# Causal masks of the transposed scores written into the buffers of both heads first, scores added to them

**Profiler page.** One profiled execution on the slowest core, in us unless ns is written; L12 is line 12 of the kernel. 1 busy time (PEld: TensorE's weight loads), 2 busy tenths in 40 slices (PEclk: granted clock), 3 DMA queues, 4 the chain that ended last, 5 costly groups with the idle time before them and its releaser, 6 DMA issues. The chain is left out here.

```text
span 3096.6 us, 49361 instructions
## 1 busy us (share of the span) xinstructions
PE 2754.1 (89%) x15616; PEld 1631.4 (53%) x15616; DVE 2261.9 (73%) x3851; ACT 1593.6 (51%) x2652; POOL 825.6 (27%) x735
## 2 busy tenths in 40 slices
PE   4888888887755799999999999999999987999998
PEld 2111111114533466566565665665665656888888
DVE  6999999996666788888888889888888752322222
ACT  2899999995311344444444444444444434444443
POOL 0000000003321544544544435445445320000000
PEclk7899999999887799999999999999999998999999
DMA  5311111100001000000000000000000001000000
GB/s 160 74 32 31 30 30 30 30 0 2 7 8 40 13 17 19 9 19 19 9 19 19 9 19 13 15 19 9 19 19 9 10 1 62 4 8 4 5 4 8
DMA packets 38906, 66.51 MB, mean 21 GB/s; under 512 B 4973, under 2 KB 23542, under 8 KB 38298
## 3 DMA queue, kind: packets, MB, share of 16 engines
q1 hardware_dynamic: 38810, 65.24, 7.5%
HBM read 37.70 MB, written 10.49 MB: 16 GB/s over the span
## 5 line engine op out<-in xcount | busy, mean ns | idle before, releaser
L357 DVE TENSOR_REDUCE s_neg_max<-s_scores 128x1 f32<-128x1024 f32 x512 | 597.5, 1214 | 35.4 <-PE s_scores L298 28.2
L382 ACT ACTIVATE s_exps<-s_scores,s_neg_max 128x1024 f32<-128x1024 f32 x512 | 569.7, 1115 | 58.2 <-DVE s_neg_max L357 54.3
L1274 DVE TENSOR_TENSOR s_exp_sum<-s_exp_sum,s_exps 128x512 f32<-128x512 f32 (+4 forms) x768 | 523.3, 724 | 19.0 <-PE s_outT L1084 14.8
L1173 ACT ACTIVATE s_exps<-s_scoresT 128x512 f32<-128x512 f32 (+3 forms) x640 | 287.1, 473 | 398.5 <-PE s_scoresT L1064 159.3
L298 PE MATMUL s_scores<-s_q_stack,s_k_stack 96*128 96x512 bf16 x1024 | 314.2, 393 | 86.3 <-ACT s_exps L382 49.8
L1232 DVE TENSOR_REDUCE s_max<-s_scores 128x1 f32<-128x132 f32 (+7 forms) x512 | 369.8, 750 | 25.9 <-PE s_scores L1038 20.2
L1063 PE MATMUL s_scoresT<-s_q,s_kHH 128*128 128x512 f32 (+3 forms) x768 | 339.8, 443 | 6.9 <-DMA s_q<-s_max_rows 1.7
L1520 ACT ACTIVATE s_hT<-s_ps_h,s_b 128x512 f32<-128x512 f32 x288 | 192.9, 691 | 225.1 <-PE s_ps_h L1453 224.3
L312 PE MATMUL s_post_acc<-s_exps,s_v_scaled 128*32 128x512 f32 x2048 | 275.9, 612 | 22.5 <-ACT post L372 21.8
L1607 DVE SCALAR_TENSOR_TENSOR s_acc<-s_ps_o,s_gates,s_acc 128x128 f32<-128x128 f32 x256 | 72.0, 344 | 304.1 <-PE s_ps_o L1466 304.1
L1084 PE MATMUL s_outT<-s_exps,s_v 128*64 128x512 f32 (+3 forms) x1280 | 293.6, 493 | 0.0
(11 more groups left out here) (198 smaller groups left out, 4684.0 us busy)
## 6 DMA issues: line engine op xcount, KB each, us to landing
s_h_batch<-hT SPq DMA_DIRECT2D x32, 512.0 KB, 3.3
s_q_stack<-q_parts SPq DMA_DIRECT2D x48, 192.0 KB
s_k_stack<-k_parts SPq DMA_DIRECT2D x48, 192.0 KB
s_w<-qkv_wT SPq DMA_DIRECT2D x32, 192.0 KB, 2.3
k_parts<-s_qk_parts SPq DMA_DIRECT2D x40, 128.0 KB, 2.4
q_parts<-s_qk_parts SPq DMA_DIRECT2D x24, 128.0 KB, 2.4
s_w<-w1T SPq DMA_DIRECT2D x1, 2304.0 KB, 9.0
s_w<-w2T SPq DMA_DIRECT2D x1, 2304.0 KB
```

Source lines behind the costliest of these rows:

```text
L357: nc.vector.tensor_reduce(nm[:, u % RING, h:h + 1], ps[n % RING][:], AX, ALU.max, negate=True).then_inc(max_ready, 1)
L382: nc.scalar.activation(e[:, u % RING, h, :], ps[n % RING][:], ACT.Exp, bias=nm[:, u % RING, h:h + 1], accum_out=den[:, u % RING, h:h + 1]) ...
L1173: nc.scalar.activation(out[:, 0:n_q], stp[r][:, 0:n_q], ACT.Exp, scale=SCALE).then_inc(st_free, 1)
L1274: nc.vector.tensor_tensor(esum[h][c][:, to], esum[h][c][:, to], e[h][RANK[m] % EB][:, of], ALU.add).then_inc(add_done, 1)
```

**Timings so far.**

| what | value |
|---|---|
| time, median of 3 runs (lowest to highest) | 3104.91 us (3101.33 to 3104.91) |
| profiled execution: its own time, span of its trace | 3098.44 us, 3096.6 us |
| granted TensorE clock of the profiled execution, mean | 0.952 |
| TensorE matmuls, busy | 2754.1 us (89%) |
| VectorE, busy | 2261.9 us (73%) |
| ScalarE, busy | 1593.6 us (51%) |
| TensorE idle ahead of the plain scores (L1037), and of that for VectorE's maxima | 53.7 us, 38.5 us |
| TensorE idle ahead of the first transposed scores matmul (L1063) | 6.9 us |

**Computes.**

```python
q, k, v = jnp.split(rms_norm(x, norm_weight) @ w_qkv.T, 3, axis=-1)   # to 16 heads of 64
q, k = apply_rope(q), apply_rope(k)
k = jnp.concatenate([pm, k], axis=2)          # 4 memory keys first
v = jnp.concatenate([pm, v], axis=2)
scores = jnp.einsum('bhid,bhjd->bhij', q, k) * scale
causal = j <= i + (kv_len - n)
scores = jnp.where(causal, scores, jnp.finfo(scores.dtype).min)
attn = jax.nn.softmax(scores, axis=-1)
out = jnp.einsum('bhij,bhjd->bhid', attn, v)
return out.transpose(0, 2, 1, 3).reshape(b, n, heads * dim_head) @ w_out.T
```

**Patch.**

`scores_t` is split. `masks_t` takes the buffer and writes the mask into it, as the matmul that starts the sum; `scores_t` adds the two score matmuls to what is there, and starts the sum itself only in steps that have no mask. In each step both heads' buffers are now taken, and both masks written, ahead of the scores of either head. The matmuls and their sizes stay the same.

```diff
+            def masks_t(m):
+                c, j, qs = span(m)
+                s, use = st_use()
+                n_q = qs.stop - qs.start
+                if j >= TC * c:
+                    cut = NPM if j == TC * c else 0
+                    nc.tensor.matmul(s[:, 0:P - cut], idb[:], maskk[:, cut:P], start=True, stop=False, skip_group_check=True)
+                if j == LAST_OF[c]:
+                    nc.tensor.matmul(s[:, n_q:n_q + NPM], idb[:], maskk[:, 0:NPM], start=False, stop=False, skip_group_check=True)
+                return s, use
...
-            def scores_t(n, p, h, m):
+            def scores_t(n, p, h, m, s):
...
-                s, use = st_use()
...
-                diag = j >= TC * c
-                nc.tensor.matmul(s[:, 0:n_q], kHH[p][h][:, keys], q1[p][h][:, at], start=True, stop=False)
-                last = nc.tensor.matmul(s[:, 0:n_q], kL1[p][h][:, keys], q2[p][h][:, at], start=False, stop=not diag)
-                if diag:
-                    cut = NPM if j == TC * c else 0
-                    last = nc.tensor.matmul(s[:, 0:P - cut], idb[:], maskk[:, cut:P], start=False, stop=True)
+                fresh = j < TC * c
+                nc.tensor.matmul(s[:, 0:n_q], kHH[p][h][:, keys], q1[p][h][:, at], start=fresh, stop=False, skip_group_check=True)
+                last = nc.tensor.matmul(s[:, 0:n_q], kL1[p][h][:, keys], q2[p][h][:, at], start=False, stop=True, skip_group_check=True)
                 if j == LAST_OF[c]:
...
-                    nc.tensor.matmul(s[:, n_q:n_q + NPM], kHH[p][h][:, keys], q1[p][h][:, at], start=True, stop=False)
-                    nc.tensor.matmul(s[:, n_q:n_q + NPM], kL1[p][h][:, keys], q2[p][h][:, at], start=False, stop=False)
-                    last = nc.tensor.matmul(s[:, n_q:n_q + NPM], idb[:], maskk[:, 0:NPM], start=False, stop=True)
+                    nc.tensor.matmul(s[:, n_q:n_q + NPM], kHH[p][h][:, keys], q1[p][h][:, at], start=False, stop=False, skip_group_check=True)
+                    last = nc.tensor.matmul(s[:, n_q:n_q + NPM], kL1[p][h][:, keys], q2[p][h][:, at], start=False, stop=True, skip_group_check=True)
                 last.then_inc(st_full, 1)
-                return use
...
             def body(n, p, before, ahead):
                 uses = {}
                 for m in range(NB + 2):
-                    for h in range(2):
-                        if before is not None and m < NB:
-                            uses[m, h] = scores_t(before, 1 - p, h, m)
+                    if before is not None and m < NB:
+                        into = []
+                        for h in range(2):
+                            s, uses[m, h] = masks_t(m)
+                            into.append(s)
+                        for h in range(2):
+                            scores_t(before, 1 - p, h, m, into[h])
```

**Outcome.** Slower: a run takes 2.6% more time than it did.

The changed kernel takes 3184.55 us (3184.15 to 3185.95), against 3104.91 us of the kernel before (3101.33 to 3111.26 over four runs): 1.0255 times as long, 95% interval 1.0237 to 1.0273. That is slower, as forecast, but by 79.6 us instead of 15 us, far outside the range.

A forecast was written before the change was run, and what follows sets the result against it. The prediction took TensorE to set the pace in the second attention; 26 us for buffer waits less 11 us for covered weight loads gave +15 us, 3119 us, 8 times in 10 between 3092 and 3135 us.

The forecast's parts named there:

- the part that it reckoned: Second attention, TensorE: 26 us charged for buffer waits less 11 us for covered weight loads, +15 us.
- The charged waits: Steps 1 and 11: head 0's scores wait for head 1's buffer, 0.4 us each, 0.8 us per pair, 26 us.
- weight loads that are better covered: Masked steps: one 0.09 us gap behind a mask goes per step, 0.7 us per pair, half counted: 11 us.
- the denser issue: Both masks together remove one weight-load gap per masked step, 8 x 0.09 = 0.7 us per pair, 0.35 us credited.

**Why the prediction was wrong in size.**

The prediction was 15 us slower; the kernel became 79.6 us slower. The direction came out right on the part that it reckoned, which was near (0.63 us a pair of heads, below); what it left out was the larger part, and that it pointed the same way was chance.

**The main cause.** With both masks ahead of the scores, those of steps 2 and 3 are issued more closely, so ScalarE's copy behind step 3 comes 0.17 us earlier, and GpSimd's subtraction for head 1, which waits for that copy, starts ahead of VectorE's addition in every pair of heads instead of every second one. VectorE then stands behind two GpSimd operations (5.0 us for two additions, against 2.95 us when it comes first), TensorE idles 2.0 to 2.4 us for VectorE's maxima in 31 cases instead of 17, and with that idle time its clock falls to the lower level. With the subtraction moved 0.3 us later in the changed kernel, by one tiny GpSimd operation ahead of it, and nothing else changed, it took 3078.34 us instead of 3184.55. With the order of steps 2 and 3 alone put back, GpSimd came first in every second pair again, and it took 3119.78 us.

**The clock is the largest part of it.** With six useless matmuls a pair put in front of the wait, so that TensorE idled 1.0 us instead of 2.3 us, the clock stayed up in 26 of 29 pairs and the changed kernel took 3117.45 us, although VectorE was as late as ever. A pair of heads divides so (a late pair is one in which VectorE stands behind two GpSimd operations):

| us a pair | before | after | difference |
|---|---|---|---|
| VectorE first, clock up | 45.93 (14 of 29 pairs) | 46.53 (with the subtraction later) | 0.60 |
| late, clock up | 1.69 (47.62 less 45.93) in 15 of 29 pairs, so 0.87 | 1.44 (47.97 with the filling less 46.53) in all | 0.57 |
| the clock's fall, the rest | 0.62 | 2.26 | 1.64 |
| mean of 29 pairs | 47.42 | 50.23 | 2.81 |

29 pairs at 2.81 us are 81 us; the medians differ by 79.6 us. The doubled number of late pairs is not all of the clock's part: 41 us at half speed in 15 late pairs before are 2.7 us each, 171 us in 29 after are 5.9 us each. With the order of steps 2 and 3 put back, TensorE's wait is 2.3 us in 15 pairs as in the kernel before, and it is 65 us, 4.3 us each. Why the fall is deeper in the changed kernel's late pairs, no run here separates.

**The charged waits: near.** The prediction charged 26 us for head 0's scores waiting until the second buffer is free at steps 1 and 11, credited 11 us for weight loads that are better covered (half of 0.7 us a pair, as the other half would only lengthen TensorE's wait for VectorE), and so came to 15 us. The waits appear where it put them (0.22 and 0.26 us at step 1, 0.38 us at step 11). The net, which is all that remains when GpSimd's subtraction is moved later in both kernels, is 11.7 us between the medians (3078.34 and 3066.65), or 0.63 x 32 = 20 us by the pairs. In these two traces the idle time of TensorE by releaser bears out the terms a pair: 0.77 us more for the buffers (0.8 charged), 0.50 us more for VectorE (0.35 reckoned). A net of 0.63 us then leaves 0.64 us that the denser issue saved (0.7 reckoned).

**The step that failed** is that VectorE's lateness was taken as given. The prediction said that TensorE sets the pace and idles only 53.7 us ahead of its plain scores, mostly for VectorE's maxima, and its sum lets a change on TensorE do no more than run into that wait; that VectorE itself could come later it put at nothing, without a reason. That wait rose from 38.5 to 72.8 us. The 38.5 us were 17 waits of 2.0 to 2.3 us in 32 pairs, and the pair of heads next to the one whose rows it read had none (45.93 us against 47.61 us). Whether it came hung on a narrow margin: GpSimd started 0.05 us ahead of VectorE in one pair and 0.03 us behind it in the next. 0.17 us on GpSimd was enough to make it come always, 0.3 us the other way to make it go in 28 of 29 pairs. The denser issue of steps 2 and 3, counted as saving, is what tipped it.

**And the clock was left out.** Before, ten of the fifteen late pairs took 49.1 to 49.2 us and four 47.6 us, with the same wait of 2.31 us: the difference, 1.5 us, was the clock's fall and already in the trace. Two such pairs of the kernel before (stretch and length in us, busy us of each engine, granted clock, DMA):

```profile
1138.40:1186.03 47.63, 45.23 (x257) 28.47 (x256) 40.95 (x58) 20.89 (x36) 21.60 (x14) 1.00 0.05 16
1231.96:1281.10 49.14, 46.74 (x256) 29.45 (x256) 41.06 (x58) 21.01 (x36) 21.15 (x14) 0.97 0.04 15
```

So the length of the wait alone does not decide the fall: four pairs with 2.31 us kept the clock, three of the changed kernel with the six useless matmuls lost it with 1.0 us.

The Trainium skill's page "SBUF — State Buffer", section "Who interferes with whom", says that a VectorE instruction with two SBUF inputs contends with a GpSimd instruction that reads SBUF, and that the order of issue decides who blocks. The trace agrees: both additions have two SBUF inputs, and a difference of 0.08 us in GpSimd's start decides between 5.13 us and 2.95 us. The Trainium skill's page "TensorE: Matmul & The Clock Gate", section "What's actually happening", says that the clock has two levels, set by how busy the engine was lately. The trace agrees here too: 0.52 behind an idle time of 2.34 us, 1.00 in a pair where 1.0 us of it was left.

**What to carry to other kernels.**

Where a loop's turns alternate between two lengths, find what alternates before costing a change: here two neighbouring pairs of 45.9 and 47.6 us differed in whether VectorE or GpSimd started first, by hundredths of a microsecond. A VectorE addition of two SBUF tensors should not be left to chance beside two GpSimd operations in a row: one tiny GpSimd operation in the right place took the kernel before from 3104.91 to 3066.65 us. And an idle time of TensorE is not only worth its length: what its clock loses behind it can be more (2.26 us a pair here, against 1.44 us for VectorE's lateness itself), and work that nobody uses can be cheaper than waiting: 192 matmuls more took 67 us off the changed kernel.

**What the runs showed of the hardware that was not expected.**

Two VectorE additions of 128x260 take 5.13 us behind two GpSimd operations and 2.95 us when the first of them starts 0.03 us ahead. In the kernel before with the subtraction later, half of the pairs had both additions ahead of GpSimd, 0.75 us for the two, and took 45.86 us against 45.93 us of the other half, where the second addition stood behind GpSimd's subtraction: here standing behind one GpSimd operation is covered, behind two it is not (47.62 us).

GpSimd's subtraction starts 0.08 us earlier in every second pair, in the kernel before (6.65 and 6.73 us behind VectorE's first rotation) as in the changed one (6.49 and 6.56 us); before, ScalarE's copy ahead of it starts at 5.03 and 5.02 us in the two. No run here shows why.
